# A third buffer for the outputs and inverses of a pair of heads, and two places less in the ring of weight blocks

**Trace summary.** The page is one execution under the profiler, slowest core; times in us unless marked ns, Lnnn a source line. Parts: engine busy times, 40 slices in busy tenths (PEclk is TensorE's granted clock), DMA queues, the critical chain, the costliest instruction groups (busy, mean ns, idle before and its releaser), DMA issues.

```text
span 567.8 us, 15650 instructions; the slowest of 8 cores (557.8 to 567.8 us)
## 1 busy us (share of the span) xinstructions
PE 520.3 (92%) x5746; PEld 244.8 (43%) x5746; DVE 336.1 (59%) x719; ACT 343.2 (60%) x436; POOL 112.9 (20%) x164
## 2 busy tenths in 40 slices
PE   2989999989899999979999999989989899989873
PEld 0546654444344444423434444434444344435542
DVE  0112346574368768634567758753668864766886
ACT  0210045645366576556777877787696998999212
POOL 9400022463432223231310111010000100101000
PEclk9988999999899999989999999999999999999997
DMA  8999866735852037736630131040000410411101
GB/s 111 154 171 158 172 95 96 117 103 134 148 141 77 23 80 188 119 66 116 174 66 22 76 96 40 21 167 30 15 20 13 159 31 12 141 39 23 59 27 76
DMA packets 32055, 50.76 MB, mean 89 GB/s; under 512 B 10988, under 2 KB 13292, under 8 KB 31980
## 3 DMA queue, kind: packets, MB, share of 16 engines
q0 software_dynamic: 14976, 31.46, 31.1%
q1 hardware_dynamic: 17004, 18.29, 10.2%
HBM read 60.92 MB, written 8.52 MB: 122 GB/s over the span
## 4 chain that ended last, share of the span: by engine, by line
PE 66%; DMA 16%; issue 5%; DVE 5%; ACT 4%; POOL 2%; SPq 1%; DVEq 0%; ACTq 0%; POOLq 0%
PE fb L1139 30%; PE ps L1243 12%; PE ob L1274 9%; DMA slot<-xT 7%; PE zb L1318 4%; ACT u L1380 4%; PE ps L1139 4%; DMA wr<-wk 3%; DMA zscr<-rz 3%; PE zb L1274 2%; PE ob L1318 1%; PE ob L1139 1%; DMA out<-x 1%; PE fb L1206 1%; PE zb L1139 1%
## 5 line engine op out<-in xcount | busy, mean ns | idle before, releaser
L1380 ACT ACTIVATE u<-ps 128x1024 f16<-128x1024 f32 (+2 forms) x288 | 265.8, 978 | 122.7 <-PE ps L1243 121.4
L1243 PE MATMUL ps<-qT,kT 64*128 64x256 f16 (+3 forms) x864 | 95.8, 303 | 9.1 <-ACT u L1380 8.8
L1274 PE MATMUL ob<-u,vx 128*64 128x256 f16 (+3 forms) x624 | 82.1, 325 | 6.6 <-ACT osb L1387 6.6
L1139 PE MATMUL fb<-slot,wr 128*64 128x512 f16 x512 | 68.6, 384 | 0.4 <-ACT xqT L1426 0.4
L1479 DVE SCALAR_TENSOR_TENSOR u<-u,cst_sb 128x256 f16<-128x256 f16 (+1 forms) x88 | 54.6, 629 | 24.1 <-ACT u L1380 23.1
L1065 POOL TENSOR_TENSOR osb<-osb,vsum 128x512 f32<-128x512 f32 (+1 forms) x36 | 31.1, 865 | 182.4 <-DVE osb L1490 124.7
L1139 PE MATMUL fb<-wo_sb,slot 128*64 128x512 f16 x464 | 62.8, 384 | 0.0
L1243 PEld LDWEIGHTS ps<-qT,kT 64*128 64x128 f16 x864 | 26.4, 94 | 73.8 <-issue 73.3
L1139 PE MATMUL fb<-wf_sb,xqT 128*64 128x512 f16 x448 | 56.8, 382 | 0.0
L1139 PE MATMUL fb<-wv_sb,slot 128*64 128x512 f16 x416 | 53.4, 390 | 0.0
L1274 PEld LDWEIGHTS ob<-u,vx 128*64 128x64 f16 x624 | 28.3, 109 | 47.8 <-issue 38.2
(11 more groups left out here) (151 smaller groups left out, 601.0 us busy)
## 6 DMA issues: line engine op xcount, KB each, us to landing
x<-x_tok POOLq DMA_DIRECT2D x16, 512.0 KB, 4.5
out<-x SPq DMA_DIRECT2D x16, 512.0 KB, 3.3
rzb<-zscr SPq DMA_DIRECT2D x48, 128.0 KB, 3.2
slot<-xT POOLq DMA_DIRECT2D x16, 256.0 KB, 18.2
wr<-wk POOLq DMA_DIRECT2D x16, 256.0 KB, 5.0
wr<-wq POOLq DMA_DIRECT2D x16, 256.0 KB, 4.5
wk_sb<-wk POOLq DMA_DIRECT2D x8, 256.0 KB, 13.7
wv_sb<-wv POOLq DMA_DIRECT2D x8, 256.0 KB, 31.8
```

The source lines that it names most:

```text
L1139: m = tensor.matmul(bk[r:r + 64, :], src[:, at + r: at + r + 64], moving, start=start, stop=stop, tile_position=(0, r))
L1243: m = tensor.matmul(pt[:, ab * 512 + col: ab * 512 + col + w], kT[r:r + 64, p * T + kt * 128: p * T + (kt + 1) * 128], qT[r:r + 64, at + q ...
L1274: m = tensor.matmul(bank[r:r + 64, qo:qo + w], vx[:, at:at + 64], u[:, ab * 512 + col: ab * 512 + col + w], start=(i == 0 and j == 0), sto ...
L1380: scalar.activation(dst, src, AF.Square, bias=RSQRT2, scale=RSQRT2).then_inc(s_square, 1)
```

**Timings so far.**

| | us |
|---|---|
| time, median of 3 runs (lowest to highest) | 568.4 (567.11 to 571.36) |
| the profiled execution's own time | 569.42 |
| its span, slowest core (core 2; the others 557.8 to 567.0) | 567.8 |
| TensorE busy | 520.3 (92%) |
| ScalarE busy | 343.2 (60%) |
| VectorE busy | 336.1 (59%) |
| GpSimd busy | 112.9 (20%) |

**Task.**

```python
# x: (8, 2048, 1024) f32, 16 heads of 64
q, k, v = proj(Wq) * 64 ** -0.5, proj(Wk), proj(Wv)      # x @ W.T, split in heads
s = einsum('bhqd,bhkd->bhqk', q, k)
attn = where(causal, 1.0 + s + 0.5 * s * s, 0.0)         # no exponential
o = einsum('bhqk,bhkd->bhqd', attn, v) / (attn.sum(-1) + 1e-6)
x = layernorm(x + merge_heads(o) @ Wo.T)
# feed-forward: each row of x rounded to int8 by its own scale, times int8 weights
x_scale = max(abs(x).max(-1), 1e-6) / 127
x_q = clip(round(x / x_scale), -128, 127)
x = layernorm(x + (x_q @ weight_q.T) * x_scale * weight_scale + bias)
```

**Change tried.**

`NO` is the number of buffers that take turns from group 1 on, three in place of two; group 0 keeps its six, three of them now shared with later tiles. The ring of weight blocks has five places in place of seven, which takes as many bytes less as the two new tiles take more. The loads of the first `x1` tiles wait for the `norm` that fits the new places, and the planner's order for the last pair's step `B` also asks for its addition.

```diff
+NO = 3
-WRING = 7
+WRING = 5
...
-    tiles_in = [load(("xl", t), 512, ("norm", t + 2) if t < NX1 else ("stored", t - NX1)) for t in range(NT)]
+    tiles_in = [load(("xl", t), 512, ("norm", min(t, NB - NO - 1) + NO) if t < NX1 else ("stored", t - NX1)) for t in range(NT)]
...
     def finish(kk, which):
         g = kk // NP
-        b = kk % (NB if g == 0 else 2)
+        b = kk % (NB if g == 0 else NO)
...
-    posts.insert(0, Job(("B",), 1, lambda: there(("spill", NK - 1))))
+    posts.insert(0, Job(("B",), 1, lambda: there(("spill", NK - 1)) and ("add", NK - 1) in at))
...
-    osb = [sb(f"osb{i}", 512, F32) for i in range(2)] + x1
-    rzb = [sb(f"rzb{i}", 512, F32) for i in range(2)]
-    rzb += [sb(f"rzb{i + 2}", 512, F32, at=place[0] + 2048 * i) for i in range(4)]
+    osb = [sb(f"osb{i}", 512, F32) for i in range(NO)] + x1[:NB - NO]
+    rzb = [sb(f"rzb{i}", 512, F32) for i in range(NO)]
+    rzb += [sb(f"rzb{i + NO}", 512, F32, at=place[0] + 2048 * i) for i in range(NB - NO)]
...
                 if t < NX1:
-                    norm_wait(lane, t + 2)
+                    norm_wait(lane, min(t, NB - NO - 1) + NO)
```

More of the change, by code:

```diff
@@ L801, in build_nc @@
     later = cst[:, 384:392]
-    assert place[0] <= nc.sbuf_usable_end, place[0]
+    assert place[0] <= nc.sbuf_usable_end, (place[0], nc.sbuf_usable_end)
     c_eps = consts[:, 1:2]
```

**After the run.** Run time went down by 0.97%.

| | before | after |
|---|---|---|
| time, median (lowest to highest), us | 568.5 (565.29 to 571.36) | 562.77 (559.33 to 566.47) |
| ratio of after to before, 95% interval | | 0.9903 (0.9879 to 0.9928) |
| span of the profiled execution, slowest core / mean of the eight, us | 567.8 / 563.6 | 564.6 / 559.0 |
| TensorE waits for the copies of outputs, mean of the eight cores, us | 4.67 | 0.30 |

The kernel became 1.0% faster: by the ratio 5.5 us of 568.5, between 4.1 and 6.9. Executions in which the cores of a die ran slower at a lower granted clock are left out of every ratio.

A forecast was written before the change was run, and what follows sets the result against it. The prediction took TensorE to bound the kernel where the change acts. From 568.4 us it took 6.6 for the copies' waits and added 2.5 for ring and order: about 564.5 us, range 558.5 to 572.

The forecast's parts named there:

- TensorE bounds the kernel there, and its idle time is all that can be won: From 80 to 280 us TensorE is busy 86.31 of 90 and 103.70 of 110 us; its gaps sum to 10.0 us.
- The 6.6 us that TensorE waited for ScalarE's copies go: TensorE waited 6.6 us in 4 places for ScalarE's copies of outputs; with a third buffer nearly all should go.
- A weight block's load holds GpSimd in front of the multiplication: A load of 4.74 us holds GpSimd, which then multiplies, ScalarE copies and TensorE goes on.
- the case that the prediction took from the chain as the longest: On the chain that ended last: the copy's wait behind GpSimd's multiplication, held by a weight block's load of 4.74 us.
- "About 6 us or more" of slack for each pair: From group 1 on, a third buffer gives each multiplication one more pair of slack, estimated from 200 us over 24 to 32 pairs.
- The charge of 2.5 us for the ring and the new order: Estimated loss of 2.5 us from five ring places instead of seven and from the order planned anew.
- The step behind the charge: GpSimd already sat 40.9 us at ring loads until blocks were used; two blocks less slack makes work behind such loads later.

**Why the prediction was right, and which of its terms was not.**

The main cause of the measured gain (5.5 us of 568.5 by the ratio, 0.9903 with an interval of 0.9879 to 0.9928) is the wait that the third buffer takes away. With the order of every engine and the ring's five places held fixed, going from two to three buffers alone took the ratio to before from 1.0018 to 0.9918, and TensorE's wait for the copies from 4.2 to 0.3 us on the mean of the cores. With before's own order and seven places the third buffer gave 0.9886 (0.9830 to 0.9941), in a kernel that leaves the weight scales out of its result to make room.

Point by point:

- **TensorE bounds the kernel there, and its idle time is all that can be won.** Right as far as the waits go; the clock, below, could be won too. TensorE is busy for 92% of the span before and after; its idle time between 80 and 280 us fell from 10.0 to 7.6 us on the slowest cores, and from 8.6 to 5.7 on the mean of the eight.
- **The 6.6 us that TensorE waited for ScalarE's copies go.** Right: 0.3 us are left on every core. The size differs by core, 1.5 to 8.6 us before, and the cores with the largest waits (8.6, 6.7, 6.6 and 5.5 us) were the four slowest (567.0, 566.8, 567.8 and 564.9 us), so the metric, the slowest core, has more to win than the mean of 4.4 us.
- **A weight block's load holds GpSimd in front of the multiplication.** Right as the trace has it, though the case that the prediction took from the chain as the longest isn't: TensorE waits 1.9 us there, at 148.6 us, and its longest wait on that core, 3.0 us, stands at 247.0, also behind a load. The worst case of all cores stands on core 4 of the kernel before; the timeline (start, length, engine, line, work, and in brackets how long the engine sat idle and for what):

```profile
143.56 1.03 PE L1139 MATMUL fb<-wv_sb,slot 128*64 128x512 f16 x8
147.60 0.53 POOL L1043 DMA_DIRECT2D wr<-wq  x1 [4.56 <-DMA wr<-wq]
148.15 1.27 POOL L1073 TENSOR_TENSOR slot<-osb,rzb 128x512 f16<-128x512 f32 x1
149.36 0.59 POOL L1043 DMA_DIRECT2D wr<-wq  x1
149.51 0.58 ACT L1387 COPY osb<-ob 128x512 f32<-128x512 f32 x1 [6.81 <-POOL slot L1073]
149.52 0.69 DVE L1497 COPY rzb<-zb 128x512 f32<-128x512 f32 x1 [9.55 <-POOL slot L1073]
```

  A load in front of the product waits 4.56 us for the last but one, the copy behind the product waits 6.81, VectorE's copy 9.55, and TensorE has nothing to do from 144.6 us on. It is not the only hold, though: with before's wait of a load for the last transfer but one left out, the wait for the copies fell only from 4.7 to 3.3 us, as the product then waited for the inverses' way through HBM (5.05 us in one place). The prediction did not need to know which of the two was late: another buffer gives slack against both.
- **"About 6 us or more" of slack for each pair.** Enough, and an underestimate: it counted 24 to 32 pairs in the 200 us, where ScalarE made 18 copies in them on each core of before. After the change ScalarE's 24 copies run from 81.8 to 373.4 us, 12.7 us from one to the next on the mean, against delays of 3.1 and 6.8 us at the longest.
- **The charge of 2.5 us for the ring and the new order.** The term that came out too large. The ring of five with its own order and two buffers measured 1.0018 of before, a cost of 1.0 us; its interval, -0.7 to 2.8, doesn't shut out 2.5 by itself. With three buffers seven places gave 0.9920 (0.9890 to 0.9951) and five 0.9903 (0.9879 to 0.9928), where the charge asked for 0.986 with seven. The step behind the charge was right: GpSimd waits longer for used blocks, 43.4 us in place of 36.8 on the mean of the cores. That wait hardly reached TensorE: TensorE waited for a ring block on one core of eight in the profile after (1.8 us), and on none before.
- **What the sum left out: the clock.** A wait of TensorE can cost more than itself. On core 4 of the kernel before, the windows around the wait above (start:end, length, then busy us of TensorE, its weight loads, VectorE, ScalarE and GpSimd, the granted clock, DMA share, GB/s):

```profile
140.00:145.00 5.00, 4.59 (x44) 2.16 (x40) 0.00 (x0) 1.19 (x2) 0.53 (x1) 1.00 0.76 132
145.00:150.00 5.00, 0.00 (x0) 0.00 (x0) 0.48 (x1) 0.49 (x2) 2.33 (x3) 0.83 0.54 151
150.00:155.00 5.00, 4.76 (x26) 1.78 (x26) 2.53 (x4) 2.11 (x4) 3.46 (x4) 0.50 0.84 124
```

  and the same core and stretch after:

```profile
140.00:145.00 5.00, 5.00 (x50) 2.46 (x50) 2.63 (x5) 3.29 (x4) 2.17 (x3) 1.00 0.70 98
145.00:150.00 5.00, 5.00 (x50) 2.13 (x48) 2.01 (x3) 2.10 (x3) 1.07 (x2) 1.00 0.86 193
150.00:155.00 5.00, 5.00 (x54) 2.13 (x52) 1.76 (x4) 2.42 (x3) 2.44 (x4) 1.00 0.67 145
```

  From 150 to 155 us TensorE, busy again, has a granted clock of 0.50, its lower level of 1.2 GHz, and gets through 26 matmuls in 4.76 us where the kernel after does 54 in 5.00. That is about 2.4 us behind a wait of 5.6. The Trainium skill (TensorE: Matmul & The Clock Gate, "HAM oscillation — how this bites in real kernels") describes a TensorE that waits between bursts and starts the next one at the lower clock; by that page the trace agrees, with 0.50 behind this wait.

  In sum the clock gave back little. Worked out from windows of 5 us between 80 and 380 us (length times what the granted clock lacks of 1.00), it cost 4.0 us on the mean of the cores before and 3.4 after. From 130 to 170 us it is 1.00 on all cores after, and was lower on 3 of 8 before. But two of those three fell together, one of them with no wait of TensorE at all (the last section shows them), and after the change it falls at other places instead, to 0.50 from 215 to 220 us on the slowest core. Nor does it always fall: on core 6 after the change TensorE waited 3.2 us at once and the clock stayed at 1.00.
- **What came back as other waits.** On the mean of the cores, waits for the copies fell by 4.4 us, but all waits from 82 to 380 us by only 3.2 (11.2 to 8.0): VectorE's block sums now cost TensorE 2.6 us in place of 0.4, and the output projection waits 1.0 us for a multiplication where it waited for none. The stretch from the first to the last copy of outputs became 4.0 us shorter (290.6 to 286.6).

  These 4.0 us are the 3.2 of the waits and the 0.6 of the clock, nearly. The ratio gives 5.5 us for the slowest core; with one profile of each kernel it isn't shown where the rest lies.

The forecast of 564.5 us (its sum, 568.4 - 6.6 + 2.5, is 564.3) lay 1.7 above the measured 562.8. The gain that it named was there and the charge against it was mostly not. That the number came so near is in part luck: 6.6 us was the wait of one core in one profile, the mean over the cores was 4.7, and the waits that came back (1.2 us), the clock (0.6 us) and the choice of the slowest core, none of them in the sum, worked in opposite directions.

**What to carry to other kernels.**

A short wait of the bounding engine for a buffer is worth its length, at times the clock behind it, and most on the slowest core: read the wait on every core before sizing it, and the granted clock over the whole stretch and not only where the wait stood. Part of what is won comes back as other waits, here 1.2 of 4.4 us. Where an in-order queue mixes transfers' issues with arithmetic that frees buffers, one more buffer is slack against every source of lateness at once; taking one source away (here the loads' wait for the last transfer but one) left most of the wait, since the next source was as late. The Trainium skill (Perfetto Trace Analysis, "Optimization Strategy") reads the same gap repeating on the busiest engine as a possible sign of too few buffers; here two to four gaps of unequal length, 1.5 to 8.6 us in all by core, were already such a sign.

**What the runs showed of the hardware.**

VectorE can be held in the middle of an instruction while GpSimd computes. From the timeline of the kernel with three buffers in before's order, slowest core:

```profile
112.31 7.66 DVE L1487 SCALAR_TENSOR_TENSOR u<-u,cst_sb 128x512 f16<-128x512 f16 x2
112.39 2.04 POOL L1073 TENSOR_TENSOR x<-x,vsum 128x512 f32<-128x512 f32 x2
...
114.39 2.47 POOL L1081 TENSOR_TENSOR slot<-osb,rzb 128x512 f16<-128x512 f32 x2
...
116.83 1.03 POOL L1073 TENSOR_TENSOR x<-x,vsum 128x512 f32<-128x512 f32 x1
117.83 1.25 POOL L1081 TENSOR_TENSOR slot<-x,rzb 128x512 f16<-128x512 f32 x1
...
119.78 0.64 PE L1282 MATMUL ob<-u,vx 128*64 128x128 f16 x4 [6.27 <-DVE u L1487]
```

and the durations of all masks on that core (min/median/max, ns):

```profile
L1487 DVE SCALAR_TENSOR_TENSOR u<-u,cst_sb x88: 356/426/7324, 75.5 to 517.3; 128x256 f16<-128x256 f16 x48, 128x512 f16<-128x512 f16 x40
```

A mask that takes 0.4 us at the median lasted 7.3 us, as long as six additions and multiplications of GpSimd in a row, and TensorE stood for 6.3 us, after which its clock was 0.50 from 120 to 125 us. The same row of GpSimd's work held another instruction of VectorE on other cores. On core 4 of the same profile it is the small addition in front of the inverses, on a tile of 64 partitions by 16 elements, 0.2 us at the median:

```profile
113.15 4.78 DVE L1517 TENSOR_SCALAR zg<-zg,consts 64x16 f32<-64x16 f32 x1 [5.44 <-DMA zg<-rzb]
```

The mask behind it came late too, and TensorE stood for 5.3 us. Masks of over 6 us stand on 4 of 8 cores in this profile, on 2 of 8 (up to 8.4 us) with three buffers and seven places, on 1 of 8 before, and on none of the 24 cores with the ring of five (4.3 us at most). The small addition lasted up to 4.8 us in this profile, up to 6.3 with three buffers and seven places, and 4.0 to 5.6 us on 7 of 8 cores of the kernel before with its loads' wait for the last transfer but one left out, where no mask was over 2.2. So which instruction is held depends on the moment; the ring of five had neither over 4.4 us. The Trainium skill (GPSIMD Engine Reference, "1. Specifications") states that GpSimd's SBUF interfaces are shared with VectorE, with contention for VectorE instructions in a 2-port mode or with two SBUF inputs. The mask has two such inputs, and the trace agrees. The small addition has one tile and one value for each partition as inputs; whether it ran in such a mode no run here shows.

The clock doesn't tell its cause by itself. On core 2 of the kernel before TensorE stood for 1.9 us (its wait for the copy at 148.6 us), and the windows around it read

```profile
145.00:150.00 5.00, 3.08 (x26) 1.12 (x22) 0.69 (x1) 1.15 (x3) 2.33 (x3) 0.81 0.83 210
150.00:155.00 5.00, 5.00 (x36) 1.81 (x36) 3.51 (x3) 2.09 (x3) 3.55 (x5) 0.67 0.74 109
155.00:160.00 5.00, 5.00 (x42) 2.12 (x38) 0.78 (x2) 3.63 (x5) 1.06 (x3) 0.81 0.51 106
160.00:165.00 5.00, 5.00 (x50) 1.88 (x48) 4.04 (x10) 2.13 (x4) 2.67 (x4) 0.93 0.65 143
```

which looks like 3.0 us of lost work behind the wait (5 us times 0.33, 0.19 and 0.07). But core 3 of the same die, where TensorE waited for nothing from 135 to 165 us, reads

```profile
145.00:150.00 5.00, 5.00 (x46) 1.76 (x44) 1.72 (x3) 2.19 (x4) 3.25 (x4) 0.87 0.73 119
150.00:155.00 5.00, 5.00 (x42) 2.25 (x40) 0.69 (x1) 3.63 (x5) 1.12 (x2) 0.81 0.74 145
155.00:160.00 5.00, 5.00 (x48) 1.83 (x44) 3.05 (x8) 1.92 (x3) 2.68 (x4) 0.81 0.55 107
160.00:165.00 5.00, 5.00 (x48) 1.97 (x46) 3.83 (x7) 3.77 (x5) 1.05 (x2) 0.94 0.72 164
```

The two cores fell together, so at least most of the fall on core 2 isn't the wait's. Nor is a fall behind a short wait certain. For one and the same copy, just ahead of 245 us, TensorE waited 1.80 us on core 0 of the kernel before and 1.84 us on core 1; the windows behind these waits read, core 0 first,

```profile
245.00:250.00 5.00, 5.00 (x32) 1.71 (x30) 2.15 (x4) 2.40 (x5) 1.59 (x2) 0.66 0.25 48
245.00:250.00 5.00, 5.00 (x50) 1.86 (x48) 2.18 (x8) 4.07 (x6) 1.41 (x2) 1.00 0.19 25
```
